# Two transformer layers on eight cores: attention steps in groups of three

### What does this kernel compute?

```python
xn = layernorm(x)
q, k, v = split(rms_norm(xn) @ w_qkv)             # 16 heads of 64, 2048 tokens
attn = softmax(q * scale @ k.T)
out = x + (attn @ v) @ w_out + (xn @ ternary(w).T * alpha + bias)
```

### What does the change do?

Steps go in groups of three (3g, 3g+1, 3g+2). TensorE issues the three `sim` of the next group, then the three `av` of this one, then fills up to the amount that the rounds before owed by this step. A big fill counts nine pieces and may be cut between two of its matmuls at a group's end. Where a step other than the group's first starts a new sum (`t % 8 == 0`), the fills due by then come ahead of its `av`. Every `sim` waits for the exponential that frees its banks, so `av` needs no wait of its own except near the end. The ring `sexp` grows from four to six buffers; a table used in layer 0 alone moves to the memory that layer 0 has, and a gap is cut by 288 floats, to make room.

```diff
+NX = 6
...
-        p("sexp", [128, 4, 1024], BF16)
+        p("sexp", [128, NX, 1024], BF16)
...
 def sim(t):
-        if t % 2 or t < 4:
-            wait(e, K.a_ex, t - 2)
+        wait(e, K.a_ex, t - 2)
...
 def av(t):
         if s == 0:
             wait(e, K.v_att, n)
-        if t % 2 or t == 64 * NU - 2:
+        if 3 * (t // 3) + 5 >= 64 * NU:
             e.wait_ge(K.a_ex, t + 1)
...
-    for k in range(NR):
-        if k + 1 < NR:
-            sim(2 * k + 2)
-            sim(2 * k + 3)
-        for f in ROUND[k]:
-            fill(f)
-        av(2 * k)
-        av(2 * k + 1)
+    def pieces():
+        for k in range(NR):
+            for f in ROUND[k]:
+                for _ in parts(f):
+                    yield k
+
+    work = pieces()
+    owed = [sum(9 if f[0] in "kqvfo" else 1 for f in fills) for fills in ROUND]
+    done = [0]
+
+    def until(count):
+        while done[0] < count:
+            next(work)
+            done[0] += 1
+
+    def due(step):
+        k = step // 2
+        return sum(owed[:k]) + (owed[k] // 2 if step % 2 and k < NR else 0)
+
+    sim(2)
+    for g in range((64 * NU + 2) // 3):
+        steps = [t for t in range(3 * g, 3 * g + 3) if t < 64 * NU]
+        for t in range(3 * g + 3, 3 * g + 6):
+            if t < 64 * NU:
+                sim(t)
+        for t in steps:
+            if t % 8 == 0 and t != steps[0]:
+                until(due(t))
+            av(t)
+        until(due(steps[-1] + 1))
+    for _ in work:
+        pass
...
 def act_attn(K, e):
-        wait(e, K.p_av, t - 3)
+        wait(e, K.p_av, t - NX + 1)
```

More of the change, by code:

```diff
@@ L116, in alloc @@
     g("selw", [128, G, 5], BF16)
-    g("cent_b", [128, G, 16], BF16)
     g("ebias_bc", [128, 16], F32)
@@ L166, in alloc @@
         p("ws3", [128, 8, 256], F32)
+        p("cent_b", [128, G, 16], BF16)
         with contextlib.ExitStack() as s3:
@@ L252, in alloc @@
             r("cnb", [128, 2, 2], F32)
-        p("gap", [128, 8560], F32)
+        p("gap", [128, 8272], F32)
         p("wqk_b", [128, 2, G, 256], BF16)
@@ L1437, in pe_attn, with parts @@
 def pe_attn(K, e):
-    def fill(f):
+    def parts(f):
         i = NFILL[f]
@@ L1458, in fill @@
                              start=(kg == 0), stop=(kg == G - 1))
+                yield
         elif f[0] in ("sk", "sq"):
@@ L1496, in fill @@
                 m = e.matmul(out=bank, lhsT=heads, rhs=K.wo_b[:, kg, at], start=(kg == 0), stop=(kg == G - 1))
+                yield
         m.then_inc(K.p_fill, 1)
+        yield
+    def fill(f):
+        for _ in parts(f):
+            pass
     def sim(t):
@@ L1524, in av @@
             for i in range(4):
-                m = e.matmul(out=K.pb[6][:, i * 66:i * 66 + 65], lhsT=K.sexp[:, t % 4, half * 512 + i * 128:half * 512 + (i + 1) * 128],
+                m = e.matmul(out=K.pb[6][:, i * 66:i * 66 + 65], lhsT=K.sexp[:, t % NX, half * 512 + i * 128:half * 512 + (i + 1) * 128],
                              rhs=K.va[:, (u // 2) % 2, jb, u % 2, h, 0:65], start=(jb == 0 and i == 0), stop=(jb == 15), skip_group_check=True)
@@ L1583, in act_attn @@
             roots(u)
-        wait(e, K.p_av, t - 3)
+        wait(e, K.p_av, t - NX + 1)
         e.wait_ge(K.p_sim, t + 1)
-        e.activation(out=K.sexp[:, t % 4, :], in_=K.pbH[t % 3][:, 0:1024], func=AF.Exp, bias=K.ebs[:, u % 2, 4 * h + c:4 * h + c + 1]).then_inc(K.a_ex, 1)
+        e.activation(out=K.sexp[:, t % NX, :], in_=K.pbH[t % 3][:, 0:1024], func=AF.Exp, bias=K.ebs[:, u % 2, 4 * h + c:4 * h + c + 1]).then_inc(K.a_ex, 1)
 def dve_attn(K, e):
```

### What does the profiler show before the change?

How to read it: one execution, slowest core, us unless ns; L and a number is a source line. 1 busy time by engine, 2 the same in 40 slices (tenths; PEclk the granted TensorE clock), 3 DMA queues, 4 the chain that set the end, 5 groups by cost and what they waited for, 6 DMA issues and landing times.

```text
span 2262.6 us, 56402 instructions; the slowest of 8 cores (2221.4 to 2262.6 us)
## 1 busy us (share of the span) xinstructions
PE 2051.1 (91%) x20842; PEld 1285.5 (57%) x20842; DVE 998.0 (44%) x2384; ACT 1458.3 (64%) x1561; POOL 702.9 (31%) x833
## 2 busy tenths in 40 slices
PE   3699999998899996678899989989999999999999
PEld 2244444444455543336566666666776667666667
DVE  4755555575122231884444344345333333333323
ACT  3434444431122222763898889889999999999983
POOL 3100000035345453313453353434213232222324
PEclk9899999999899998899999999999999999999999
DMA  9787888999797884873213322312253222322236
GB/s 214 198 158 159 166 151 153 131 139 247 243 298 250 260 232 168 261 245 103 64 38 101 90 65 74 111 55 76 72 140 93 57 82 62 95 67 76 58 117 202
DMA packets 141494, 315.22 MB, mean 139 GB/s; under 512 B 22614, under 2 KB 71766, under 8 KB 137260
## 3 DMA queue, kind: packets, MB, share of 16 engines
q0 software_dynamic: 34096, 127.25, 27.8%
q1 hardware_dynamic: 95756, 163.64, 23.1%
q10 hardware_dynamic: 11376, 20.71, 2.4%
HBM read 377.91 MB, written 117.18 MB: 219 GB/s over the span
## 4 chain that ended last, share of the span: by engine, by line
PE 77%; DVE 7%; DMA 5%; ACT 4%; issue 4%; DVEq 2%; another core or an unknown queue 1%; POOL 1%; ACTq 0%; SPq 0%; POOLq 0%
PE pbH L1511 12%; PE pbH L915 11%; PE pbH L1457 11%; PE pbH L1525 10%; PE pbH L1487 6%; PE pbH L1496 5%; PE pbH L523 4%; PE pbH L500 4%; PE pbH L443 3%; PE pbH L1483 3%; PE pbH L527 2%; PE pbH L900 1%; DMA wq_b<-wqT 1%; PE pbH L1461 1%; ACT sexp L1586 1%
## 5 line engine op out<-in xcount | busy, mean ns | idle before, releaser
L1586 ACT ACTIVATE sexp<-pbH,ebs 128x1024 bf16<-128x1024 f32 x1024 | 1069.6, 1115 | 96.5 <-PE pbH L1511 53.7
L1525 PE MATMUL pbH<-va,sexp 128*128 128x65 bf16 x8192 | 339.4, 194 | 26.8 <-DVE att L1666 17.6
L1511 PE MATMUL pbH<-qx,kx 64*128 64x512 bf16 x2048 | 321.3, 388 | 24.1 <-ACT sexp L1586 20.5
L1525 PEld LDWEIGHTS pbH<-va,sexp 128*128 128x128 bf16 x8192 | 318.1, 98 | 42.4 <-issue 32.2
L1457 PE MATMUL pbH<-xn,wqk_b 128*128 128x256 bf16 x2048 | 271.0, 276 | 2.9 <-SPq L275 2.2
L929 ACT CAST yb<-pbH 128x1024 bf16<-128x1024 f32 x79 | 79.9, 1012 | 287.2 <-PE pbH L915 164.6
L1457 PEld LDWEIGHTS pbH<-xn,wqk_b 128*128 128x128 bf16 x2048 | 184.5, 98 | 129.3 <-issue 108.5
L915 PE MATMUL pbH<-wsl,xgT 128*128 128x512 bf16 x1024 | 232.7, 381 | 3.7 <-DMA wsl<-wb,widx 3.0
L1331 POOL TENSOR_TENSOR sqs<-kx 128x256 bf16<-128x256 bf16 x128 | 78.5, 614 | 424.7 <-DVE kx L1605 418.1
L630 ACT ACTIVATE sg<-pbH 128x1024 bf16<-128x1024 f32 x64 | 65.5, 1024 | 169.7 <-PE pbH L500 169.7
L915 PEld LDWEIGHTS pbH<-wsl,xgT 128*128 128x128 bf16 x1024 | 97.9, 98 | 111.0 <-issue 5.9
(11 more groups left out here) (248 smaller groups left out, 2902.0 us busy)
## 6 DMA issues: line engine op xcount, KB each, us to landing
wb<-Wr POOLq DMA_DIRECT2D x16, 2048.0 KB, 23.7
yd<-yb ACTq DMA_DIRECT2D x79, 256.0 KB
xr<-x1f SPq DMA_DIRECT2D x64, 256.0 KB
out<-xo SPq DMA_DIRECT2D x64, 256.0 KB, 2.4
xn<-x SPq DMA_DIRECT2D x20, 512.0 KB, 5.5
x1d<-xn SPq DMA_DIRECT2D x20, 512.0 KB, 12.1
ohl<-wqkv SPq DMA_DIRECT2D x40, 256.0 KB
x1p<-x1d SPq DMA_DIRECT2D x18, 512.0 KB
```

Of the source, the lines that this page charges most:

```text
L1511: m = e.matmul(out=K.pb[2 * (t % 3) + half][:], lhsT=K.kx[rows, u % 2, lay, jb * 128:(jb + 1) * 128], rhs=K.qx[rows, u % 2, lay, c * TC:(c ...
L1525: m = e.matmul(out=K.pb[6][:, i * 66:i * 66 + 65], lhsT=K.sexp[:, t % 4, half * 512 + i * 128:half * 512 + (i + 1) * 128], rhs=K.va[:, (u ...
L1586: e.activation(out=K.sexp[:, t % 4, :], in_=K.pbH[t % 3][:, 0:1024], func=AF.Exp, bias=K.ebs[:, u % 2, 4 * h + c:4 * h + c + 1]).then_inc( ...
```

### How fast was the old version?

| quantity | value |
|---|---|
| time, median of 3 runs | 2259.26 us |
| the profiled execution's own time | 2264.2 us |
| its span, slowest core | 2262.6 us |
| spans of the eight cores | 2221.4 to 2262.6 us |
| PE busy | 2051.1 us, 91% |
| ACT busy | 1458.3 us, 64% |
| exponentials, L1586 | 1024 of 1115 ns, 1069.6 us |
| value products, L1525 | 8192 matmuls, 339.4 us |
| scores, L1511 | 2048 matmuls, 321.3 us |

### What happened to the run time?

Change in run time: +18.9%.

The changed kernel takes 2688.99 us (median of 4 runs) against 2259 us for the kernel before. The ratio is 1.189, 95% interval 1.184 to 1.194: slower by some 430 us, over four times the loss that was forecast and far outside the range. (In some runs one die or both ran at a lower clock and took longer; the medians hold these, while the ratios, the 2259 us and the times of profiled executions are from the other, undisturbed runs.) The profiled execution took 2681.55 us, its span is 2680.0 us.

What follows compares the result with a forecast made beforehand. The prediction took TensorE to set the attention stage's pace, ScalarE close behind. A new wait of 145 us less 30 and 18 us saved gave about 100 us net, so 2355 us, between 2285 and 2420.

Steps and rivals of the forecast that it cites:

- TensorE sets the pace, with ScalarE 2 to 3% behind: Attention stage: TensorE's matmuls follow without a gap; ScalarE has at most three steps (3.2 us) in hand, so waits are not absorbed.
- Every eighth step starts a sum that needs VectorE's normalised output: Value product starting a sum: TensorE waits 1.4 us twice and 0.6 us once, 1.13 us on average, 128 times, 145 us.
- That wait is the only thing the change adds: TensorE in the attention stage: the only addition named was the 145 us wait for normalised output; none for the fill bank.
- Fewer switches between kinds of matmul: TensorE, scores in threes: a third of the switches go, saving 0.02 to 0.04 us a step, about 30 us in 1024 steps.
- The other side: VectorE's chain overlaps half fills and scores better than read, ScalarE runs at its own pace through six buffers: about 2225 us.
- the old waits: TensorE's waits for the normalised output in the kernel before, 18 us or so, expected to go.

### Why the direction was forecast and the size was not

The main cause of the outcome: grouping the steps in threes put TensorE's fills back to back and directly ahead of a sum's start, so TensorE, which sets the pace of the stage, waits for VectorE, which was busy for only 30% of the stage but was asked too late. In the attention stage TensorE's waits on VectorE went from 21.2 us to 417.7 us; the span went from 2262.6 to 2680.0 us. With TensorE's order put back in pairs and all else as changed, six buffers included, the kernel took 2259.03 us, ratio 0.998 (0.995 to 1.001) to the kernel before. So TensorE's order, the grouping with it, is the whole loss.

Point by point:

- *TensorE sets the pace, with ScalarE 2 to 3% behind, so a wait of TensorE is not absorbed.* Right. In six traces of the same work, in five orders of TensorE's and VectorE's queues, the span less TensorE's waits stays between 2215 and 2253 us, while the spans run from 2255 to 2680 us.
- *Every eighth step starts a sum that needs VectorE's normalised output, and eight is no multiple of three; TensorE would wait 1.13 us on average, 145 us in all.* Right in kind and by position, too small in size. Measured: 175.8 us in 124 waits, 1.42 us each: 1.63 and 1.68 us in the two positions of a sum's start for which 1.4 us were forecast, 0.92 us in the third, for which 0.6 us were. The term was a fifth too small: I took the reciprocal's start and two durations from the trace, but left out the gap between the reciprocal and the product that reads it (0.08 us in the trace before, from 1309.28 to 1309.36 us) and the hand-over (0.14 us) back to TensorE. With VectorE told to normalise before it evicts, this wait fell to 22.5 us and the profiled execution from 2681.55 to 2564.45 us.
- *That wait is the only thing the change adds; waits for the fills' bank were put at nothing.* This step failed, and it is most of the miss. I saw that the fills of one round and the value product behind them had lost what stood between; I did not ask it of the fills and the next fills. Three steps carry one and a half rounds of fills, so in most groups two rounds' fills meet (252 waits in 342 groups), and they share one PSUM bank. The second round waits for 0.42 and 0.41 us of eviction and the hand-overs, 1.01 us, some 0.7 us where there is one eviction. That sums to 241.9 us, more than the wait I had foreseen. Everything needed was in hand: the diff has one bank for all fills, and the trace before had the evictions' times. With the value products moved between the two rounds' fills these waits fell to 83.2 us and the ratio to the kernel before from 1.189 to 1.101.
- *Fewer switches between kinds of matmul save about 30 us.* Right as far as the traces show, and given back. In the chain of the kernel before, four score matmuls, a fill and sixteen value products take 0.54 + 0.98 + 0.48 = 2.00 us, so one and a half such rounds 3.00 us. In the changed kernel, where nothing waits, six score matmuls, one and a half fills and twenty-four value products take 0.75 + 1.31 + 0.83 = 2.89 us. An estimate from these: 0.11 us in each of 342 groups, 38 us. But the eight matmuls of a fill take 1.03 us right behind a wait and 0.87 us in the flow, so each of the 252 waits costs some 0.16 us on top of its idle time, an estimate of 40 us. Without its waits the span is 17 us longer, not shorter; 3.5 us of that lie before the stage. The granted clock in the stage was 0.98 before and 0.96 after, and its share in the rest was not told apart.
- *The other side: VectorE's chain overlaps with fills and scores, and six buffers let ScalarE run at its own pace, 2225 us.* It did not come. The exponential waited 469.2 us for scores. Six buffers hold finished exponentials, but what ran short were unfinished scores, whose three pairs of banks the change left as they were; and with the old order six buffers gave nothing.

So the forecast was 145 for the new wait, nothing for the fill bank, 30 saved on switches and 18 on the old waits, 97 us in all. The traces have 158 more for the normalised output, 238 more for the fill bank, 9 more for exponentials, 5 less for GpSimd and 17 more without waits, together the 417.4 us by which the span grew.

That a fill waits for both evictions, though each reads only its own half of the bank, is how all these kernels are written. The Trainium skill, PSUM — Partial Sum Buffer, section "PSUM bank collisions raise a hardware error", gives guarding by bank as the simple form of its rule (bank and group of 32 partitions): two engines that touch different columns of one bank in the same partitions at the same time still collide. No run here shows such a collision. The Trainium skill, Perfetto Trace Analysis, section "Optimization Strategy", reads a gap that repeats on the engine that should be saturated as a possible lack of SBUF or PSUM for the next tile. The trace agrees: the gap of 1.01 us ahead of the fills repeats through the stage, and what TensorE waits for there is the one fill bank, not yet read out.

An attempt to remove both waits shows how tight it is. With the value products between the two rounds' fills and VectorE's normalisation ahead of its evictions, the wait for the normalised output was down to 2.8 us, but that for evictions was 207.0 us, and the time 2500 us, no better than with the value products moved alone (2493 us). VectorE's evictions (0.8 us) and its normalisation (0.67 us from the reciprocal's start to the product's end, 1805.45 to 1806.12 us in that trace) come one after the other, and inside a group there is too little other work for TensorE to cover both. What stays open is whether a second fill bank would make threes pay; that was not tried, since all eight banks are in use.

### What carries over to other kernels?

When an in-order engine's work is regrouped, list for every buffer that is used again what now stands between two uses of it, not only for the buffer that the change is about; the time of the other engine's eviction and hand-over must fit in between. Check a group size against the periods of the work around it: here three divided neither the two steps of a fill round nor the eight of a sum, and both misfits turned into waits. And more buffers behind the stage that is short give nothing: find which side of the ring runs dry first.

### What did the runs show of the hardware?

VectorE, busy for 30% of the changed stage (40% of the shorter stage before), set the time of a stage that it had held up for 21.2 us before. A reused bank costs well more than its evictions' durations: from the end of the last matmul at 2010.5 us to the next fill at 2011.51 us there are 1.0 us for 0.76 us of evictions as the chain counts them, the rest is hand-over. A stop of TensorE's fill in mid-accumulation, with score matmuls and value products into other banks in between, cost nothing that the chain shows: no second weight load (2048 loads for 2048 projection matmuls before and after), and five and three matmuls take together what eight do. What costs is a start right behind a wait, 0.16 us. The chains of the two kernels (start, duration, what), all at a granted clock of 1.00, the kernel before first:

```profile
1807.47 0.54 PE pbH L1511 x4
1808.01 0.98 PE pbH L1457 x8
1808.99 0.48 PE pbH L1525 x16
```

```profile
2007.78 0.71 PE pbH L1458 x5
...
2010.07 0.33 PE pbH L1458 x3
...
2077.25 0.75 PE pbH L1520 x6
2078.01 0.83 PE pbH L1534 x24
2078.84 0.87 PE pbH L1458 x8
...
2094.03 1.03 PE pbH L1458 x8
```

The five at 2007.78 us and the eight at 2094.03 us come right behind a wait for an eviction (0.71 + 0.33 = 1.04 us against 1.03 us), the three and the eight at 2078.84 us do not.
